# A decoder block: the last norms move from GpSimd to ScalarE, and the split operands go in pairs of tiles

## The diff under test

- The high and low parts are made for two k-tiles in one instruction; the rings have three pairs instead of six tiles, the ring of raw second operands four pairs instead of eight tiles, and one transfer brings two tiles. The sums and differences of the first operands are also made in pairs.
- Beta is added to x2 by GpSimd at the beginning of the second block, through a buffer and a second array in device memory (x2b), from which the residual is loaded later.
- The variance's root is a Sqrt on ScalarE, its reciprocal is taken on VectorE. For the outer norm the sum comes from the accumulator of the residual add, and the centred squares are summed on ScalarE (Square with a bias and an accumulator) instead of bn_stats on VectorE.
- In p2 and p3 the order of splitting and norms is written out tile by tile on both engines. The first norm of a tile of batch 1 now begins before p2's last pairs are split.
- The weight sums are spaced a little closer, and gamma is loaded earlier.

```diff
 MU = 2 * NP
-RD = 6
-NX = 8
+PAIRS = NP // 2
+RD = 3
+NX = 4
...
+    return 2 + (4 * k + 1) // 3
...
-        oa = [x[:, 2 * i:2 * i + 2] for x, i in ((xT_hi[0], 0), (xT_hi[0], 1), (xT_hi[0], 2), (xT_hi[0], 3), (xT_lo[0], 0), (xT_lo[0], 1))]
-        ob = [x[:, 2 * i:2 * i + 2] for x, i in ((xT_lo[0], 2), (xT_lo[0], 3), (x1_hi, 0), (x1_hi, 1), (x1_hi, 2), (x1_hi, 3))]
-        s3 = [s3_own[:, 0], s3_own[:, 1]] + [spare[:, i] for i in range(4)]
-        s3_of = lambda k: s3[k % len(s3)]
+        pairs_of = lambda x, i: x[:, 4 * i:4 * i + 4].rearrange("p (s h) c -> p s h c", h=2)
+        oa = [pairs_of(x, i) for x, i in ((xT_hi[0], 0), (xT_hi[0], 1), (xT_lo[0], 0))]
+        ob = [pairs_of(x, i) for x, i in ((xT_lo[0], 1), (x1_hi, 0), (x1_hi, 1))]
+        s3 = [s3_own[:], spare[:, 0:2], spare[:, 2:4]]
+        s3_of = lambda j: s3[j % len(s3)]
...
+        junk = flat2(rT)
+        stat_n, mv = sb("stat_n", [P, TILES, NH, 6], F32), sb("mv_f", [P, TILES, 2], F32)
+        root, rstd = sb("root_f", [P, 2, TILES], F32), sb("rstd_f", [P, 2, TILES], F32)
+        total, nmean, square_sum, nbias = [sb(n, [P, TILES], F32) for n in ("total", "nmean", "square_sum", "nbias")]
+        eps = sb("eps_f", [P, 2], F32)
...
             def load_x2(n):
                 if n == 0:
-                    sp.wait_ge(S["oa_lo_done"], step("p4", NP - 1) + 1)
+                    sp.wait_ge(xb_st, 16 * TILES)
+                    sp.wait_ge(S["oa_lo_done"], step("p4", PAIRS - 1) + 1)
                 if n == BT:
-                    sp.wait_ge(S["oa_lo_done"], step("p5", NP - 1) + 1)
+                    sp.wait_ge(S["oa_lo_done"], step("p5", PAIRS - 1) + 1)
                 i = order[n]
-                sp.dma_start(x2b[n], x2_dram[i * P:(i + 1) * P, :]).then_inc(x2b_in[n], 16)
+                sp.dma_start(x2b[n], x2b_dram[i * P:(i + 1) * P, :]).then_inc(x2b_in[n], 16)
...
-            def oa_hi_out(phase, k):
-                s = step(phase, k)
+            def oa_hi_out(phase, j):
+                s = step(phase, j)
                 if s >= RD:
                     consumed(act, s - RD)
                 else:
                     act.wait_ge(S["op_used"], product_index(MU - 1, 0) + 1)
-                a_ready(act, phase, k)
-                act.activation(oa[s % RD][:, 0], a_raw(phase, k), ACT.Copy).then_inc(S["oa_hi_done"], 1)
-
-            def ob_hi_out(phase, k):
-                s = step(phase, k)
-                if 2 <= s < RD:
+                a_ready(act, phase, j)
+                act.activation(oa[s % RD][:, :, 0], a_raw(phase, j), ACT.Copy).then_inc(S["oa_hi_done"], 1)
+
+            def ob_hi_out(phase, j):
+                s = step(phase, j)
+                if 1 <= s < RD:
                     act.wait_ge(S["op_used"], product_index(MU - 1, 1) + 1)
                 act.wait_ge(d_in[s % NX], 16 * (s // NX + 1))
-                act.activation(ob[s % RD][:, 0], d_raw[:, s % NX], ACT.Copy).then_inc(S["ob_hi_done"], 1)
+                act.activation(ob[s % RD][:, :, 0], pair(d_raw, s % NX), ACT.Copy).then_inc(S["ob_hi_done"], 1)
...
+            def first_root(n):
+                act.wait_ge(S["mv_done"], n + 1)
+                act.activation(root[:, 0, n:n + 1], mv[:, n, 1:2], ACT.Sqrt, bias=eps[:, 0:1]).then_inc(S["rootA_done"], 1)
+
+            def last_root(n):
+
+                act.wait_ge(S["nmean_done"], n + 1)
+                if n >= 1:
+                    act.wait_ge(S["square_done"], n)
+                act.activation(junk, ffn[order[n]], ACT.Square, bias=nmean[:, n:n + 1],
+                               accum_out=square_sum[:, n:n + 1]).then_inc(S["square_done"], 1)
+                act.wait_ge(S["square_done"], n + 1)
+                act.activation(root[:, 1, n:n + 1], square_sum[:, n:n + 1], ACT.Sqrt, bias=eps[:, 0:1],
+                               scale=1.0 / EMB).then_inc(S["rootB_done"], 1)
+
             def final_norm(n):
                 i = order[n]
                 act.wait_ge(S["nb_done"], n + 1)
                 act.activation(ffn[i], ffn[i], ACT.Identity, bias=nbias[:, n:n + 1], scale=rstd[:, 1, n:n + 1]).then_inc(S["out_done"], 1)
 
+            act.wait_ge(S["eps_done"], 1)
+            act.activation(eps[:, 1:2], eps[:, 0:1], ACT.Sqrt)
...
+            for phase in PHASES[:-2]:
+                for j in range(PAIRS):
+                    oa_hi_out(phase, j)
+                    ob_hi_out(phase, j)
+                    if j == 2 and phase == "p7":
                         save("p1", 0, S["p1s_done"])
-                    if k == 7 and phase == "p6":
+                    if j == 2 and phase == "p6":
                         save("p7", 1, S["p7s_done"])
-                    oa_hi_out(phase, k)
-                    ob_hi_out(phase, k)
-            for n in range(TILES):
+            for j in range(4):
+                oa_hi_out("p2", j)
+                ob_hi_out("p2", j)
+            first_root(0)
+            oa_hi_out("p2", 4)
+            ob_hi_out("p2", 4)
+            last_root(0)
+            first_root(1)
+            oa_hi_out("p3", 0)
+            ob_hi_out("p3", 0)
+            final_norm(0)
+            last_root(1)
+            first_root(2)
+            oa_hi_out("p3", 1)
+            ob_hi_out("p3", 1)
+            final_norm(1)
+            last_root(2)
+            first_root(3)
+            oa_hi_out("p3", 2)
+            ob_hi_out("p3", 2)
+            final_norm(2)
+            last_root(3)
+            oa_hi_out("p3", 3)
+            ob_hi_out("p3", 3)
+            final_norm(3)
+            oa_hi_out("p3", 4)
+            ob_hi_out("p3", 4)
+            first_root(BT)
+            for n in range(BT, TILES):
+                last_root(n)
+                if n + 1 < TILES:
+                    first_root(n + 1)
                 final_norm(n)
...
-                dve.tensor_tensor(oa[s % RD][:, 1], a_raw(phase, k), oa[s % RD][:, 0].bitcast(F32), ALU.subtract).then_inc(S["oa_lo_done"], 1)
+                dve.tensor_tensor(oa[s % RD][:, :, 1], a_raw(phase, j), oa[s % RD][:, :, 0].bitcast(F32), ALU.subtract).then_inc(S["oa_lo_done"], 1)
                 dve.wait_ge(S["ob_hi_done"], s + 1)
-                dve.tensor_tensor(ob[s % RD][:, 1], d_raw[:, s % NX], ob[s % RD][:, 0].bitcast(F32), ALU.subtract).then_inc(S["ob_lo_done"], 1)
+                dve.tensor_tensor(ob[s % RD][:, :, 1], pair(d_raw, s % NX), ob[s % RD][:, :, 0].bitcast(F32), ALU.subtract).then_inc(S["ob_lo_done"], 1)
...
-            def scale_and_add(n, halves):
+            def centre(n, halves):
 
                 i = order[n]
                 dve.wait_ge(S["st_done"], halves)
-                dve.bn_aggr(mv[:, 0, n], stat_n[:, n].rearrange("p h s -> p (h s)")).then_inc(S["mvA_done"], 1)
-                dve.wait_ge(S["mvA_done"], n + 1)
-                dve.scalar_tensor_tensor(out=ffn[i], in0=ffn[i], scalar=mv[:, 0, n, 0:1], in1=gamma,
+                dve.bn_aggr(mv[:, n], stat_n[:, n].rearrange("p h s -> p (h s)")).then_inc(S["mv_done"], 1)
+                dve.wait_ge(S["mv_done"], n + 1)
+                dve.scalar_tensor_tensor(out=ffn[i], in0=ffn[i], scalar=mv[:, n, 0:1], in1=gamma,
                                          op0=ALU.subtract, op1=ALU.mult).then_inc(S["gam_done"], 1)
+
+            def add_x2(n):
+
+                i = order[n]
+                dve.wait_ge(S["rootA_done"], n + 1)
+                dve.reciprocal(rstd[:, 0, n:n + 1], root[:, 0, n:n + 1]).then_inc(S["rsA_done"], 1)
+                dve.wait_ge(S["rsA_done"], n + 1)
                 dve.wait_ge(S["gam_done"], n + 1)
-                dve.wait_ge(S["rsA_done"], n + 1)
-                dve.wait_ge(S["x2b_done"], n + 1)
+                dve.wait_ge(x2b_in[n], 16)
                 dve.scalar_tensor_tensor(out=ffn[i], in0=ffn[i], scalar=rstd[:, 0, n:n + 1], in1=x2b[n],
-                                         op0=ALU.mult, op1=ALU.add).then_inc(S["res_done"], 1)
-
-            def last_stats(n):
-                i = order[n]
+                                         op0=ALU.mult, op1=ALU.add, accum_out=total[:, n:n + 1]).then_inc(S["res_done"], 1)
                 dve.wait_ge(S["res_done"], n + 1)
-                for h in range(NH):
-                    ins = dve.bn_stats(stat[:, n % 2, h], ffn[i][:, h * BANK:(h + 1) * BANK])
-                ins.then_inc(S["stB_done"], 1)
-                dve.wait_ge(S["stB_done"], n + 1)
-                dve.bn_aggr(mv[:, 1, n], stat[:, n % 2].rearrange("p h s -> p (h s)")).then_inc(S["mvB_done"], 1)
-
+                dve.tensor_scalar(nmean[:, n:n + 1], total[:, n:n + 1], -1.0 / EMB, None, ALU.mult).then_inc(S["nmean_done"], 1)
+
+            def last_bias(n):
+                dve.wait_ge(S["rootB_done"], n + 1)
+                dve.reciprocal(rstd[:, 1, n:n + 1], root[:, 1, n:n + 1]).then_inc(S["rsB_done"], 1)
+                dve.wait_ge(S["rsB_done"], n + 1)
+                dve.tensor_tensor(nbias[:, n:n + 1], nmean[:, n:n + 1], rstd[:, 1, n:n + 1], ALU.mult).then_inc(S["nb_done"], 1)
+
```

(210 more changed lines are left out.)

75 lines of the change are left out of this document (21 added, 54 removed).

## What the kernel has to compute

```python
def _layernorm(x, axis=-1, eps=1e-05):
    m = jnp.mean(x, axis=axis, keepdims=True)
    v = jnp.var(x, axis=axis, keepdims=True)
    return (x - m) / jnp.sqrt(v + eps)
def _L0_ffn_ref(hidden_states, gate_w, up_w, down_w, fc1_w, fc2_w, expert_w, ln_gamma, ln_beta):
    logits = jnp.einsum('bsh,he->bse', hidden_states, gate_w)
    routing_weights, selected_experts = jax.lax.top_k(logits, K)
    h = jax.nn.relu(jnp.einsum('bsh,hi->bsi', hidden_states, up_w)) ** 2
    shared_out = jnp.einsum('bsi,ih->bsh', h, down_w)
    x_latent = jnp.einsum('bsh,hl->bsl', hidden_states, fc1_w)
    expert_out = jnp.einsum('bsl,lm->bsm', x_latent, expert_w)
    moe_out = expert_out * jnp.sum(routing_weights, axis=-1, keepdims=True)
    routed_out = jnp.einsum('bsl,lh->bsh', moe_out, fc2_w)
    return _layernorm(shared_out + routed_out, ln_gamma, ln_beta)   # (x-mu)*rsqrt(var+eps)*gamma+beta
...
x = _layernorm(x + _L0_attn_ref(x, ...))
x = _layernorm(x + _L0_xattn_ref(x, ctx, ...))
x = _layernorm(x + _L0_ffn_ref(x, ...))
```

## Baseline

| | before |
|---|---|
| median of three executions | 726.86 us |
| the profiled execution's own time | 727.43 us |
| its span in the trace | 725.6 us |
| TensorE matmul busy | 623.6 us (86%) |
| VectorE busy | 439.1 us (61%) |
| ScalarE busy | 287.0 us (40%) |
| GpSimd busy | 159.8 us (22%) |
| mean granted TensorE clock | 0.952 |

### Profiler output for the unedited kernel

How to read it: one execution, slowest core, us unless ns; L and a number is a source line. 1 busy time by engine, 2 the same in 40 slices (tenths; PEclk the granted TensorE clock), 3 DMA queues, 4 the chain that set the end, 5 groups by cost and what they waited for, 6 DMA issues and landing times.

```text
span 725.6 us, 8094 instructions
## 1 busy us (share of the span) xinstructions
PE 623.6 (86%) x2952; PEld 501.3 (69%) x2960; DVE 439.1 (61%) x625; ACT 287.0 (40%) x414; POOL 159.8 (22%) x185
## 2 busy tenths in 40 slices
PE   4698698886379899989999999998999999995680
PEld 3487477674356668758888888887888888884470
DVE  6847789998787624023323142218966499685976
ACT  4555556554453523223233322114445444442302
POOL 3333375555612200000000000000000023027334
PEclk9899999999779999999999999999999999998885
DMA  9654425443843392654275462602332352610202
GB/s 344 207 165 150 123 87 172 145 117 78 270 125 95 120 283 90 203 173 145 78 241 173 146 208 82 202 1 100 118 117 90 100 201 90 232 59 29 117 1 116
DMA packets 79145, 101.51 MB, mean 140 GB/s; under 512 B 23937, under 2 KB 54913, under 8 KB 79105
## 3 DMA queue, kind: packets, MB, share of 16 engines
q1 hardware_dynamic: 76800, 92.59, 39.7%
q10 hardware_dynamic: 2304, 8.39, 3.5%
HBM read 75.79 MB, written 20.97 MB: 133 GB/s over the span
## 4 chain that ended last, share of the span: by engine, by line
PE 52%; DVE 7%; POOL 4%; issue 1%; ACT 0%; POOLq 0%; DVEq 0%
PE acc_b L1162 30%; PE acc_a L1191 12%; PE acc_b L1191 8%; POOL f1b L1559 1%; DVE stat_f L1467 1%; POOL veps_f L1563 1%; DVE stat_n L1447 1%; POOL rstd_f L1565 1%; DVE x1T_hi L1398 1%; PE acc_a L1128 1%; PE acc_a L1129 1%; DVE x2T_hi L1396 0%; PE acc_a L1116 0%; DVE ffn_hi L1460 0%; DVE ffn_lo L1460 0%
## 5 line engine op out<-in xcount | busy, mean ns | idle before, releaser
L1330 DVE TENSOR_TENSOR u_lo<-u_raw,u_hi 128x1024 fp32r<-128x1024 f32 x18 | 22.1, 1226 | 125.9 <-ACT u_hi L1234 125.9
L1559 POOL TENSOR_TENSOR f2b<-f2b,hx 128x1024 f32<-128x1024 f32 x4 | 10.9, 2756 | 341.5 <-DMA f2b<-x_scratch 341.5
L1162 PE MATMUL acc_b<-x2T_hi,u_hi 128*128 128x512 f32 x160 | 63.3, 396 | 0.0
L1162 PE MATMUL acc_b<-x1T_hi,u_hi 128*128 128x512 f32 x160 | 62.4, 390 | 0.0
L1162 PE MATMUL acc_b<-x2T_hi,u_lo 128*128 128x512 f32 x160 | 62.4, 390 | 0.0
L1162 PE MATMUL acc_b<-x2T_lo,u_hi 128*128 128x512 f32 x160 | 62.3, 390 | 0.0
L1162 PE MATMUL acc_b<-x1T_hi,u_lo 128*128 128x512 f32 x160 | 62.3, 389 | 0.0
L1162 PE MATMUL acc_b<-x1T_lo,u_hi 128*128 128x512 f32 x160 | 62.3, 389 | 0.0
L1191 PE MATMUL acc_a<-x1T_hi,x2T_hi 128*128 128x512 f32 x168 | 42.9, 412 | 14.4 <-DVE x1T_hi L1398 14.4
L1191 PEld LDWEIGHTS acc_a<-x1T_hi,x2T_hi 128*128 128x128 f32 x168 | 33.3, 200 | 22.4 <-DVE x2T_hi L1396 15.2
L283 PE MATMUL qkv_ps<-w_hi,xT_hi 128*128 128x512 f32 (+1 forms) x128 | 36.8, 370 | 13.8 <-DVE w_lo L642 9.4
(11 more groups left out here) (220 smaller groups left out, 1422.7 us busy)
## 6 DMA issues: line engine op xcount, KB each, us to landing
t_scratch<-d_raw SPq DMA_DIRECT2D x20, 512.0 KB, 3.8
d_raw<-t_scratch SPq DMA_DIRECT2D x40, 256.0 KB, 2.6
c_sb<-in_ctx_dram ACTq DMA_DIRECT2D x16, 512.0 KB, 4.7
u_raw<-in_L_ffn_up_w_dram SPq DMA_DIRECT2D x16, 512.0 KB, 5.9
d_raw<-in_L_ffn_down_w_dram SPq DMA_DIRECT2D x16, 512.0 KB, 5.8
d_raw<-in_L_ffn_down_w_dram SPq DMA_DIRECT2D x24, 256.0 KB, 3.1
x_sb<-in_x_dram SPq DMA_DIRECT2D x8, 512.0 KB, 5.4
res<-in_x_dram SPq DMA_DIRECT2D x8, 512.0 KB, 3.4
```

Of the source, the lines that this page charges most:

```text
L1162: mm = pe.matmul(acc_b[:, q % 4], s, v, start=(k == 0 and i == 0), stop=(k == KT - 1 and i == 2))
L1330: dve.tensor_tensor(u_lo[:, m % 2], u_raw[:, m % 2], u_hi[:, m % 2].bitcast(F32), ALU.subtract).then_inc(S["u_lo_done"], 1)
L1559: pool.tensor_tensor(x2b[n], x2b[n], beta, ALU.add).then_inc(S["x2b_done"], 1)
```

## On the chip

The kernel now needs 3.1% less time.

The kernel after takes 705.83 us (median; 703.20 to 713.94 us), the kernel before, on the same chip, 727.18 us. The ratio is 0.969, 95% interval 0.963 to 0.975: 21 us less. The highest of these executions was a disturbed one and is left out of the ratio; the median of the other three is 704.69 us, so by it each difference from "after" further down would be 1.1 us larger. The forecast was 707 us, between 701 and 716.

The account below looks back on a forecast made before the run. TensorE bounds the kernel until p2 hands over to p3, then waits for VectorE's late operands. TensorE ends near 691 us, the last tile's chain and store at 704, plus a microsecond or so and 1.3 us: 707 us, between 701 and 716.

Parts of the forecast that it names:

- What bounds the kernel there: From p2's hand-over to p3: TensorE waits for operands VectorE splits late behind GpSimd; four beta adds, 10.26 us, in the chain.
- The roots: In the kernel before, each root on GpSimd costs VectorE a wait of 0.77 us.
- Less work on VectorE: At the end a row tile costs VectorE 4.7 us, where it took 6.2 us before.
- The pairs: Ahead of p1 the first low parts are twice as long, 1.3 us lost; pairs up to p3's second come in time.
- The last pair of p3: It comes some 5 us late, behind p2's four adds and four bn_stats; TensorE then ends near 691 us.
- a microsecond or so: Allowance for clock and semaphores, added to the 704 us at which the last tile's store ends.
- The last tile: At the end: starts about 693 us, then 4.7 us on VectorE, 3.3 us through the norm, 3.0 us store: 704 us.
- The other side: Pairs starve TensorE at many of 35 hand-overs, clock 0.74 through p2 and p3: about 733 us; slower had chance 0.03.

## Afterwards

### Why the forecast held, and where its terms were off

The forecast was 707 us, and the kernel took 705.83 us. The main cause of the 21 us is that VectorE hands the split operands of p2's end and of p3 to TensorE sooner: it no longer stands behind GpSimd's queue of adds (worth 8.6 us by itself, between the start of p2 and the end) and it no longer makes the outer norm's statistics (8.7 us). That the number came out so near is in part luck: two errors of size cancel at the last pair of p3, and a third, ahead of p1, is hidden because the products ended 1.3 us earlier in the trace of the kernel after. What was forecast of each part, and what the runs say:

- **What bounds the kernel there.** Forecast: TensorE waits from the end of p2 on for operands that VectorE splits late, because VectorE stands behind GpSimd. Right: from the start of p2 to the end the kernel took 95.7 us before and 73.9 us after. In the kernel before, GpSimd's four beta adds stood ahead of a root, and VectorE waited 7.8 us for that root. With only these adds moved behind the roots of batch 1, the kernel before took 720.1 us instead of 726.9, and this stretch was 8.6 us shorter.
- **The roots.** Forecast: a root on GpSimd costs VectorE a wait of about 0.8 us. Right for a root of the inner norm: with the roots alone put back on GpSimd the kernel after took 712.5 us, and the stretch was 4.0 us longer, with waits of 0.75 us behind such a root and 0.44 us behind one of the outer norm.
- **Less work on VectorE.** Forecast: a row tile costs VectorE 4.7 us at the end. Measured 4.75 us. This is as large a part as the queue of adds: with the outer norm's statistics back on VectorE the kernel after took 718.4 us and the stretch was 8.7 us longer, 5.5 us of it before the last pair of split operands and 3.2 us after it. ScalarE took the squares at no cost in the chain, except once, behind the last tile. The three amounts, 8.6, 4.0 and 8.7 us, add up to 21.3 us, and the pairs cost 2.2 us in the same stretch, so of the 21.8 us some 2.7 are left. The amounts come from different starting points and are no exact shares, and what the new order of work gives by itself was not tried.
- **The pairs.** Forecast: no gain, 1.3 us lost ahead of p1. With the pairs alone the kernel was slower than before, 731.4 us (ratio 1.006, interval 1.003 to 1.009), and part of it, 2.2 us, lay behind the start of p2, where the forecast had no cost. Ahead of p1 the size was off: from the last product to the end of p1 the trace of before has 29.5 us (491.62 to 521.11), that of after 32.2 us (490.29 to 522.47), 2.7 us more. Only 1.1 us of it is the longer gap, 3.1 us instead of 2.1. The other 1.6 us are the clock: granted 1.00 right behind the gap before, 0.60 from 493.5 to 496.5 us after, between its two levels, 1.2 and 2.4 GHz. It is not a pure cost of pairs: the kernel before with its adds moved, which has single tiles and a gap of 2.1 us, also showed 0.68 in the 2.8 us behind it. And yet p2 began at 631.28 us, where 602.71 + 27.20 + 1.3 = 631.2 us puts it: the products had ended 1.3 us earlier in this trace, which no part of the forecast named.
- **The last pair of p3.** Forecast: some 5 us late. TensorE waited 0.7 us for the pair before it, which the forecast did not name, and 3.0 us for this one, so the wait was 1.3 us over-estimated. The clock behind it was under-estimated, at "a microsecond or so" with the semaphores: the first 18 matmuls after the wait took 6.9 us (676.03 to 682.94) where 18 at full clock take 4.1 us, and the granted clock from 676 to 680 us was 0.50, the lower level. The two errors nearly cancel: TensorE ended at 692.6 us (691.11 + 1.52), forecast 691 with that microsecond on top. The fall itself is not certain: with beta added late the same wait, 3.02 us, left the clock at 1.00. With this pair split ahead of the four bn_stats the wait fell to 0.7 us, the clock stayed at 1.00, and the stretch was 4.2 us shorter.
- **The last tile.** Forecast: start at 693 us, a chain of 8.0 us, a store of 3.0 us. Measured: start at 694.02, end of the norm at 702.12 (8.1 us), end of the span at 705.2 (3.1 us). From span to time the forecast added 1.3 us, the median less the span of another execution; the traced one itself has 1.8 us, before (727.43 less 725.6) and after (706.96 less 705.2).
- **The other side.** It was named that pairs starve TensorE at many hand-overs. In the kernel after there was no wait of TensorE in p7, p6, p4, p5 and p2: 27.20 us a phase, as before. Its price of 733 us was larger than its reason: two phases of 27.20 us at a clock of 0.74 add 19 us, which gives 726.

Switching tables was no cost: behind the block's first Sqrt, the 16 roots, the squares and the norms ran with no further load. In the trace the load stands once in this block, at 253.4 us, 1.283 us long, before the products begin, and ScalarE then waited 2.67 us for TensorE. The Trainium skill's page "ScalarE: Activation LUTs", section "What ACT_TABLE_LOAD costs", gives the same 1283 ns for a load, and its section "Table sets: the hidden batching unit" says that exponentials and square roots lie in different sets; here the exponentials are all in the first block. The trace agrees on the load, and no run here mixes the two.

That beta was moved out of the way altogether, and not only behind other work, is worth something too: added late, by a GpSimd that had nothing else to do, it gave 709.8 us against 705.8, and the stretch was 2.0 us longer, although there the clock did not fall behind the last pair of p3.

### What to carry to other kernels

When TensorE waits for an engine, write down that engine's order of work, with the time of each piece and the moment at which TensorE needs its result, and count a small operation on a third engine with everything that stands ahead of it in that engine's queue: here a root of two small operations, 0.20 and 0.56 us, cost a wait of 7.8 us. Take work off the engine that is late, even if the total grows: a pass over each of eight tiles cost ScalarE's chain only once, behind the last tile, and cost 8.7 us on VectorE. Price a wait of TensorE of three microseconds as a range, from its length to twice its length, because the clock can fall and come back later than the data: behind 3.01 us it cost 2.8 us more, behind 3.02 us in another run nothing.

### What the runs showed of the hardware

- **Beside GpSimd's adds a VectorE operation can grow by about the length of one add.** A subtraction of 1.22 us on 128 x 1024 float32 took 3.42 us, a centring of 1.28 us took 3.42 us, and a subtraction of 0.68 us on 128 x 512 took 2.89 us: 2.1 to 2.2 us more at either size, where one add alone takes 2.35 us. Four adds took 9.35 us while VectorE stood still and 10.3 to 12.4 us beside its work. The Trainium skill's "GPSIMD Engine Reference", section "Specifications", says that GpSimd and VectorE share their SBUF interfaces and contend when a VectorE instruction has two SBUF inputs. The trace agrees for these operations, which have two. It goes the other way too: with the adds of the kernel before moved behind the roots, four subtractions on 128 x 512 kept their 0.68 us, and one of the four adds took 4.66 us instead of 2.35.
- **TensorE's clock and short waits.** After a wait of 3.01 us it was granted 0.50 of its speed for the next 4 us, but after one of 3.02 us, with beta added late, 1.00 for the next 4 us; after one of 2.7 us in that same run 0.61 (652 to 656 us); after two of 0.7 us, with the last pair split first, 1.00. After gaps of 2.1 us, one trace shows 1.00 and another 0.68, with the same code there. So the length of a wait alone does not say what the clock does here.
- **A GpSimd operation on one column varies a lot:** with the roots back on GpSimd, the same `tensor_scalar` on 128 x 1 took 0.19 us or 1.26 us, and the power 0.55 us or 1.41 us. The cause was not looked for. The 16 roots on ScalarE took 0.28 to 0.30 us each.
